# More buffers and later stages in the edge passes of a four-layer graph network

**Profile.** How to read it: one execution, slowest core, us unless ns; L and a number is a source line. 1 busy time by engine, 2 the same in 40 slices (tenths; PEclk the granted TensorE clock), 3 DMA queues, 4 the chain that set the end, 5 groups by cost and what they waited for, 6 DMA issues and landing times. The chain is left out here.

```text
span 9457.9 us, 113158 instructions
## 1 busy us (share of the span) xinstructions
PE 4895.7 (52%) x32954; PEld 4008.1 (42%) x32954; DVE 4442.4 (47%) x16073; ACT 1987.3 (21%) x4736; POOL 5296.7 (56%) x5311
## 2 busy tenths in 40 slices
PE   4566667765665653566664555555333334433322
PEld 3344444444555553555662444444233333322222
DVE  9656556655656555222333555555434433211113
ACT  9123223321111113111112111111222222211100
POOL 0345445536656553666664666664566665466665
PEclk9778878877878885555556767676666666755555
DMA  0111111125555552555553666665244443233333
GB/s 13 27 31 33 33 32 35 35 66 128 146 138 141 139 136 55 111 116 116 117 117 108 186 182 181 182 186 143 75 134 139 137 137 118 72 93 92 95 90 84
DMA packets 1304022, 992.26 MB, mean 105 GB/s; under 512 B 287713, under 2 KB 1192995, under 8 KB 1303411
## 3 DMA queue, kind: packets, MB, share of 16 engines
q0 software_dynamic: 183088, 354.04, 15.0%
q1 hardware_dynamic: 700995, 378.73, 14.3%
q10 hardware_dynamic: 419328, 252.26, 10.0%
HBM read 615.45 MB, written 368.89 MB: 104 GB/s over the span
## 5 line engine op out<-in xcount | busy, mean ns | idle before, releaser
L1000 POOL DMA_INDIRECT l_rows<-tab,by_src x1664 | 1670.3, 1004 | 1062.8 <-issue 454.8
L802 POOL DMA_INDIRECT sorted_dst<-pay,place_i x783 | 821.5, 1049 | 909.9 <-DVE place_i L725 694.1
L1000 POOL DMA_INDIRECT l_rows<-tab,by_dst x832 | 864.5, 1039 | 621.7 <-DVE l_val L1254 302.5
L1000 POOL DMA_INDIRECT l3a_rows<-tab,by_dst x832 | 803.8, 966 | 446.3 <-issue 235.2
L1000 POOL DMA_INDIRECT l3b_rows<-tab,by_dst x832 | 792.8, 953 | 432.8 <-issue 230.3
L1453 PE MATMUL l3b_ps_o<-l3b_rows,l3b_sel 128*128 128x128 f32 x1664 | 374.2, 404 | 823.2 <-DVE l3b_sel L1480 416.2
L1147 PE MATMUL l_ps_z<-l_win,l_sel_t 128*128 128x128 f32 x3328 | 763.9, 357 | 39.4 <-issue 21.0
L1193 ACT ACTIVATE l_sums<-l_ps_o 128x528 f32<-128x528 f32 (+1 forms) x416 | 256.5, 617 | 2106.4 <-remote 1218.9
L1453 PEld LDWEIGHTS l3b_ps_o<-l3b_rows,l3b_sel 128*128 128x128 f32 x1664 | 331.7, 300 | 866.2 <-issue 435.2
L1137 PE MATMUL l_ps_p<-ident,l_weight 16*128 16x16 f32 (+1 forms) x416 | 109.6, 264 | 1116.9 <-ACT l_weight L1199 734.8
L1480 DVE TENSOR_SCALAR l3b_sel<-iota,by_dst 128x128 f32<-128x128 f16 x832 | 183.0, 293 | 1011.1 <-remote 891.0
(11 more groups left out here) (428 smaller groups left out, 12867.2 us busy)
## 6 DMA issues: line engine op xcount, KB each, us to landing
parts<-l_sums ACTq DMA_DIRECT2D x416, 264.0 KB
l_win<-win SPq DMA_DIRECT2D x1664, 64.0 KB
parts<-l3a_sums SPq DMA_DIRECT2D x208, 512.0 KB
l_row<-slot_rows ACTq DMA_DIRECT2D x624, 128.0 KB
parts<-l_sums ACTq DMA_DIRECT2D x208, 272.0 KB
parts<-l3b_sums SPq DMA_DIRECT2D x208, 256.0 KB
low_bc<-lo_rows SPq DMA_DIRECT2D x194, 256.0 KB
l_rows<-tab,by_src POOLq DMA_INDIRECT x1664
```

What stands on the lines that cost most here:

```text
L802: pool.indirect_dma_start(sorted_dst, bass.IndirectOffsetOnAxis(ap=place_i[:, 4 * DST + s % 4, g:g + 1], axis=0), pay[:, col(s, g), :], No ...
L1000: pool.indirect_dma_start(rows[:, q, g, :], None, table, bass.IndirectOffsetOnAxis(ap=index[:, k * G + g:k * G + g + 1], axis=0))\
```

**Timings so far.**

| | us |
|---|---|
| median of 3 timed runs (9365.87 to 9413.9) | 9409.87 |
| profiled execution, its own time | 9459.66 |
| its span | 9457.9 |
| PE busy | 4895.7 (52%) |
| DVE busy | 4442.4 (47%) |
| ACT busy | 1987.3 (21%) |
| POOL busy | 5296.7 (56%) |

**Reference program.**

```python
# layer 0 (4 heads), dst with self loops; layer 2 is alike: 8 heads, dot product of Q and K, by src
e = leaky_relu(x_l[src] + x_r[dst], 0.2)
logits = einsum('ehc,hc->eh', e, att)
p = exp(logits - segment_max(logits, dst)[dst])
alpha = p / (segment_sum(p, dst)[dst] + 1e-16)
out = segment_sum(x_l[src] * alpha[:, :, None], dst)
# layer 1
e = exp(clip(leaky_relu(score_t[tgt_idx] + score_s[src_idx], 0.2), -2.0, 2.0))
attention = e / (segment_sum(e, tgt_idx)[tgt_idx] + 1e-09)
output = segment_sum(h[src_idx] * attention[:, None], tgt_idx)
# layer 3, twice
msg = (h[src] + rel_emb[etype]) @ Wn[l]
agg = segment_sum(msg, dst) * norm
```

**Modification.** In the attention passes the scans of group j move from turn j+2 to j+3 of VectorE's loop, the selections and values from turn j+3 to j+5, the weights' transpose and the sums on TensorE from turns j+3 and j+4 to j+4 and j+6. The score transposes get two PSUM banks instead of one, the values three buffers instead of two, and the sums are made in halves of two tiles in three banks. In the edge score pass the selection matrix for spreading is made a group earlier, the spreading matmuls stand one turn further ahead of the sums, and there are more buffers of windows, matrices and sums. In the sum passes the selection matrices get 8 or 4 buffers instead of 2 and the sums 8 or 3 PSUM banks; the type counts are made in halves with five banks. The ring of gathered rows stays as it is.

```diff
@@ -1051,6 +1051,8 @@
 WB = 4
 RB = 6
 OB = 4
+OP = 3
+VB = 3
...
-        val = kit.sb(f"{name}_val", [P, 2, G, w])
+        val = kit.sb(f"{name}_val", [P, VB, G, w])
...
-        ps_s = kit.ps(f"{name}_ps_s", [hg, P])
+        ps_s = [kit.ps(f"{name}_ps_s{i}", [hg, P]) for i in range(2)]
         ps_p = kit.ps(f"{name}_ps_p", [P, G, heads])
-        ps_o = [kit.ps(f"{name}_ps_o{i}", [P, 2, 512]) for i in range(2)]
+        ps_o = [kit.ps(f"{name}_ps_o{i}", [P, 2 * w]) for i in range(OP)]
...
-            for k in range(GROUPS + 4):
+            for k in range(GROUPS + 6):
                 if 0 <= k - 2 < GROUPS:
                     j = k - 2
                     pe.wait_ge(score_done, j + 1)
-                    wait_count(pe, diff_done, j)
-                    pe.transpose(ps_s, score[:, j % 2], c.ident[:]).then_inc(score_ps, 1)
-                if 0 <= k - 3 < GROUPS:
-                    j = k - 3
+                    wait_count(pe, diff_done, j - 1)
+                    pe.transpose(ps_s[j % 2], score[:, j % 2], c.ident[:]).then_inc(score_ps, 1)
+                if 0 <= k - 4 < GROUPS:
+                    j = k - 4
                     pe.wait_ge(exp_done, j + 1)
                     wait_count(pe, weight_done, j)
...
-                if 0 <= k - 4 < GROUPS:
-                    j = k - 4
+                if 0 <= k - 6 < GROUPS:
+                    j = k - 6
                     pe.wait_ge(val_done, j + 1)
-                    wait_count(pe, sums_done, j - 1)
-                    for g in range(G):
-                        mm = pe.matmul(ps_o[j % 2][:, g // 2, g % 2 * w:(g % 2 + 1) * w], sel[:, j % 3, g],
-                                       val[:, j % 2, g], start=True, stop=True)
-                    mm.then_inc(sums_ps, 1)
+                    for h in range(2):
+                        m = 2 * j + h
+                        wait_count(pe, sums_done, m - OP + 1)
+                        for i in range(2):
+                            mm = pe.matmul(ps_o[m % OP][:, i * w:(i + 1) * w], sel[:, j % 3, 2 * h + i],
+                                           val[:, j % VB, 2 * h + i], start=True, stop=True)
+                        mm.then_inc(sums_ps, 1)
...
+                if 0 <= k - 4 < GROUPS:
+                    j = k - 4
+                    act.wait_ge(weight_ps, j + 1)
+                    wait_count(act, sums_ps, 2 * (j - VB + 1))
+                    act.activation(val[:, j % VB, :, D:w], ps_p, ACT.Copy).then_inc(weight_done, 1)
+                if 0 <= k - 6 < GROUPS:
+                    j = k - 6
+                    wait_count(act, stored[j % OB], 16 * (j // OB))
+                    for h in range(2):
+                        m = 2 * j + h
+                        act.wait_ge(sums_ps, m + 1)
+                        act.activation(sums[:, j % OB, 2 * h:2 * h + 2].rearrange("p g w -> p (g w)"), ps_o[m % OP],
+                                       ACT.Copy).then_inc(sums_done, 1)
                 if 0 <= k - 3 < GROUPS:
                     j = k - 3
-                    act.wait_ge(weight_ps, j + 1)
-                    wait_count(act, sums_ps, j - 1)
-                    act.activation(val[:, j % 2, :, D:w], ps_p, ACT.Copy).then_inc(weight_done, 1)
-                if 0 <= k - 4 < GROUPS:
-                    j = k - 4
-                    act.wait_ge(sums_ps, j + 1)
-                    wait_count(act, stored[j % OB], 16 * (j // OB))
-                    act.activation(sums[:, j % OB].rearrange("p (i g) w -> p i (g w)", i=2),
-                                   ps_o[j % 2][:, :, 0:2 * w], ACT.Copy).then_inc(sums_done, 1)
-                if 0 <= k - 2 < GROUPS:
-                    j = k - 2
                     act.wait_ge(diff_done, j + 1)
                     wait_count(act, weight_ps, j - 1)
                     act.activation(weight[:, j % 2], diff[:, j % 2], ACT.Exp).then_inc(exp_done, 1)
...
-            for k in range(-1, GROUPS + 4):
+            for k in range(-1, GROUPS + 5):
                 if k + 1 < GROUPS:
                     j = k + 1
                     dve.wait_ge(row_in[j % RB], 16 * (j // RB + 1))
                     wait_count(dve, z_done, j - 1)
                     dve.tensor_single_scalar(sel_t[:, j % 2].rearrange("p g e -> p (g e)"), row[:, j % RB],
                                              c.lane[:, 0:1], ALU.is_equal).then_inc(sel_t_done, 1)
-                if 0 <= k - 2 < GROUPS:
-                    j = k - 2
+                if 0 <= k - 3 < GROUPS:
+                    j = k - 3
                     dve.wait_ge(score_ps, j + 1)
                     dve.wait_ge(run_in[j % RB], 16 * (j // RB + 1))
-                    dve.tensor_tensor_scan(prefix[:, j % 2], run[:, j % RB, 0:P], ps_s, -BIG, ALU.add, ALU.max)\
+                    dve.tensor_tensor_scan(prefix[:, j % 2], run[:, j % RB, 0:P], ps_s[j % 2], -BIG, ALU.add, ALU.max)\
...
-                if 0 <= k - 2 < GROUPS:
-                    j = k - 2
+                if 0 <= k - 3 < GROUPS:
+                    j = k - 3
                     dve.wait_ge(prefix_done, j + 1)
                     dve.tensor_tensor_scan(top[:, j % 2, ::-1], run[:, j % RB, P:2 * P][:, ::-1], prefix[:, j % 2, ::-1], -BIG,
                                            ALU.add, ALU.max).then_inc(top_done, 1)
-                if 0 <= k - 3 < GROUPS:
-                    j = k - 3
-                    wait_count(dve, sums_ps, j - 2)
+                if 0 <= k - 5 < GROUPS:
+                    j = k - 5
+                    wait_count(dve, sums_ps, 2 * (j - 2))
                     for g in range(G):
                         dve.tensor_single_scalar(sel[:, j % 3, g], c.iota16[:, 0:P],
                                                  slot[:, j * G + g:j * G + g + 1], ALU.is_equal)
-                if 0 <= k - 2 < GROUPS:
-                    j = k - 2
+                if 0 <= k - 3 < GROUPS:
+                    j = k - 3
                     dve.wait_ge(top_done, j + 1)
                     wait_count(dve, exp_done, j - 1)
-                    dve.tensor_tensor(diff[:, j % 2], ps_s, top[:, j % 2], ALU.subtract).then_inc(diff_done, 1)
-                if 0 <= k - 3 < GROUPS:
-                    j = k - 3
+                    dve.tensor_tensor(diff[:, j % 2], ps_s[j % 2], top[:, j % 2], ALU.subtract).then_inc(diff_done, 1)
+                if 0 <= k - 5 < GROUPS:
+                    j = k - 5
                     dve.wait_ge(weight_done, j + 1)
-                    dve.tensor_tensor(val[:, j % 2, :, 0:D].rearrange("p g (h d) -> p g h d", h=heads),
+                    dve.tensor_tensor(val[:, j % VB, :, 0:D].rearrange("p g (h d) -> p g h d", h=heads),
                                       rows[:, j % RING, :, v0:v0 + D].rearrange("p g (h d) -> p g h d", h=heads),
-                                      replicate(val[:, j % 2, :, D:w], 3, width), ALU.mult).then_inc(val_done, 1)
+                                      replicate(val[:, j % VB, :, D:w], 3, width), ALU.mult).then_inc(val_done, 1)
...
+    LAG, XB, TB1, SB, WB1, EB = 1, 2, 4, 4, 8, 3
...
         kit = Kit(nc, st)
         rows = kit.sb("l1_rows", [P, RING, G, w])
-        win = kit.sb("l1_win", [P, WB, G, 4])
+        win = kit.sb("l1_win", [P, WB1, G, 4])
         row = kit.sb("l1_row", [P, RB, G * P], F16)
-        sel_t = kit.sb("l1_sel_t", [P, 2, G, P])
-        sel = kit.sb("l1_sel", [P, 2, G, P])
+        sel_t = kit.sb("l1_sel_t", [P, TB1, G, P])
+        sel = kit.sb("l1_sel", [P, SB, G, P])
         e = kit.sb("l1_e", [P, 2, 3, G])
         weight = kit.sb("l1_weight", [P, 2, G])
         sums = kit.sb("l1_sums", [P, OB, G, w])
-        ps_x = [kit.ps(f"l1_ps_x{i}", [P, G, 4]) for i in range(2)]
-        ps_o = [kit.ps(f"l1_ps_o{i}", [P, 2, 512]) for i in range(2)]
+        ps_x = [kit.ps(f"l1_ps_x{i}", [P, G, 4]) for i in range(XB)]
+        ps_o = [kit.ps(f"l1_ps_o{i}", [P, 2, 512]) for i in range(EB)]
...
-            for k in range(GROUPS + 3):
+            for k in range(GROUPS + 3 + LAG):
                 if k < GROUPS:
-                    b = k % WB
+                    b = k % WB1
                     pe.wait_ge(sel_t_done, k + 1)
-                    pe.wait_ge(win_in[b], 16 * G * (k // WB + 1))
-                    wait_count(pe, add_done, k - 1)
+                    pe.wait_ge(win_in[b], 16 * G * (k // WB1 + 1))
+                    wait_count(pe, add_done, k - XB + 1)
                     for g in range(G):
-                        mm = pe.matmul(ps_x[k % 2][:, g], sel_t[:, k % 2, g], win[:, b, g], start=True, stop=True)
+                        mm = pe.matmul(ps_x[k % XB][:, g], sel_t[:, k % TB1, g], win[:, b, g], start=True, stop=True)
                     mm.then_inc(spread_done, 1)
-                if 0 <= k - 3 < GROUPS:
-                    j = k - 3
+                if 0 <= k - 3 - LAG < GROUPS:
+                    j = k - 3 - LAG
                     pe.wait_ge(sel_done, j + 1)
-                    wait_count(pe, sums_done, j - 1)
```

(93 more changed lines are left out.)

**After the run.** The kernel now needs 0.56% more time.

The changed kernel takes 9459.38 us (median of 35 runs, 9418.48 to 9547.7) against 9413.9 us (35 runs) for the kernel before: ratio 1.0056, 95% interval 1.0038 to 1.0074. It is slower by half a per cent, where 2.4% was forecast.

The account below looks back on a forecast made before the run. The prediction took GpSimd's gathers of neighbour rows to pace all five edge passes. From 9410 us it took 220 for relaxed chains and added 450 for lost cover, giving 9640 us, 8 in 10 between 9150 and 10250.

Parts of the forecast that it names:

- GpSimd's gathers pace the passes, and only its waits can be won.: Edge passes: 832 gathers each set the pace; only waits for values, 271.1 us in second attention pass's 1250, are winnable.
- Relaxed chains give 220 us back.: TensorE, VectorE, ScalarE: shorter catch-up after stalls saves 80 us per attention pass, 40 edge score, 10 per sum pass.
- The ring holds 8 groups, so later values mean 10 us less cover for each late landing, plus 450 us.: Attention passes: 18 late landings at 10 us cost 180 us each; edge score pass 90 us; plus 450 us together.
- The cover: Gathered groups issued beyond a late one in the attention passes: five before, three after, some 2 x 5 us less.
- a misread row: Last sum pass: ScalarE's idle 19.76 and 21.80 us, taken as proof that late landings of gathered rows are real.

**Why the prediction was wrong.**

The forecast was 9640 us, 2.4% slower; measured was 0.56% slower. The direction was right and for a wrong reason.

*"GpSimd's gathers pace the passes, and only its waits can be won."* The time of one gather hardly moved (1039 ns before and 1026 after in the first attention pass, 953 and 960 in the last sum pass), and the loss shows in GpSimd's waits for the values, 302.5 to 374.4 us in the first attention pass. That part holds.

*"Relaxed chains give 220 us back."* They gave nothing clear of noise beside the gathers. With the edge score and sum passes changed alone, the kernel takes 0.9985 of the time before (0.9966 to 1.0004), at most some 30 us. In the attention passes the wait for the transposed scores went away, and VectorE spent as long one instruction further on: 510 us of waits before, 523 after, in 1250 us of the second. With nearly all gathers of the attention passes and the last sum pass left out, the same change wins 31 us of 860 in the first attention pass, 25 of 257 in the sum pass and 1 of 828 in the second attention pass.

*"The ring holds 8 groups, so later values mean 10 us less cover for each late landing, plus 450 us."* This is the step that failed. The cover is worth nothing: with 10 and 9 slots in its attention passes the changed kernel took 1.0077 of the time before (1.0053 to 1.0100), and with 8 slots, on another chip, 1.0056 (1.0038 to 1.0074); and the kernel before with 6 slots took 0.9971. Nor do later values cost measurably: moved one turn, with the scan left early, they gave 1.0007 (0.9985 to 1.0030).

The step rested on a misread row. ScalarE sat idle 19.76 and 21.80 us before two of its copies early in the last sum pass, and this was taken for late rows. The timeline of TensorE in the same stretch of the kernel before says otherwise (start, duration, idle before and what ended it):

```profile
8161.23 2.05 PE L1453 MATMUL l3b_ps_o<-l3b_rows,l3b_sel 128*128 128x128 f32 x8 [2.40 <-DMA l3b_rows<-tab,by_dst]
8166.23 2.05 PE L1453 MATMUL l3b_ps_o<-l3b_rows,l3b_sel 128*128 128x128 f32 x8 [2.95 <-DMA l3b_rows<-tab,by_dst]
8171.33 2.05 PE L1453 MATMUL l3b_ps_o<-l3b_rows,l3b_sel 128*128 128x128 f32 x8 [3.05 <-DMA l3b_rows<-tab,by_dst]
8187.38 2.07 PE L1453 MATMUL l3b_ps_o<-l3b_rows,l3b_sel 128*128 128x128 f32 x8 [14.00 <-issue]
8209.77 2.08 PE L1453 MATMUL l3b_ps_o<-l3b_rows,l3b_sel 128*128 128x128 f32 x8 [20.32 <-DVE l3b_sel L1480]
```

The rows of the first three groups land in step, every 5 us, and TensorE starts each group at once (a group's four matmuls are eight records). The copies of the groups started at 8166.23 and 8171.33 come at 8186.44 and 8208.83. What is late is the signal that TensorE has finished. Over the 208 groups of this pass the copy starts a median 7.7 us behind the recorded end of the group's last matmul; with the gathers left out it is 0.04 us. And in that run the pass still issues its first 32 gathers: the copies of two groups that TensorE started while they went out are 16 us behind, and from the seventh group on no copy is more than 2 us behind.

The next two groups, started 22 us apart, are copied together:

```profile
8217.98 1.08 ACT L1463 ACTIVATE l3b_sums<-l3b_ps_o 128x512 f32<-128x512 f32 x2 [8.55 <-remote]
```

*What the runs show in its place.* The changed sum pass shows more of it, since TensorE may be eight groups ahead there. Its timeline:

```profile
8567.94 1.13 PE L1468 MATMUL l3b_ps_o<-l3b_rows,l3b_sel 128*128 128x128 f32 x8 [2.99 <-ACT l3b_sums L1482]
8572.27 2.05 PE L1468 MATMUL l3b_ps_o<-l3b_rows,l3b_sel 128*128 128x128 f32 x8 [3.20 <-issue]
...
8587.30 0.77 PE L1468 MATMUL l3b_ps_o<-l3b_rows,l3b_sel 128*128 128x128 f32 x2 [3.00 <-DMA l3b_rows<-tab,by_dst]
8589.85 0.37 PE L1468 MATMUL l3b_ps_o<-l3b_rows,l3b_sel 128*128 128x128 f32 x1 [1.79 <-issue]
8591.95 0.37 PE L1468 MATMUL l3b_ps_o<-l3b_rows,l3b_sel 128*128 128x128 f32 x1 [1.73 <-issue]
...
8603.16 0.37 PE L1468 MATMUL l3b_ps_o<-l3b_rows,l3b_sel 128*128 128x128 f32 x1 [3.13 <-issue]
8605.97 0.37 PE L1468 MATMUL l3b_ps_o<-l3b_rows,l3b_sel 128*128 128x128 f32 x1 [2.44 <-issue]
8608.06 0.37 PE L1468 MATMUL l3b_ps_o<-l3b_rows,l3b_sel 128*128 128x128 f32 x1 [1.72 <-issue]
8609.46 0.37 PE L1468 MATMUL l3b_ps_o<-l3b_rows,l3b_sel 128*128 128x128 f32 x1 [1.03 <-issue]
8610.15 0.37 PE L1468 MATMUL l3b_ps_o<-l3b_rows,l3b_sel 128*128 128x128 f32 x1 [0.33 <-issue]
```

ScalarE's copies and GpSimd's gathers in the same stretch:

```profile
8582.17 0.60 ACT L1482 ACTIVATE l3b_sums<-l3b_ps_o 128x512 f32<-128x512 f32 x1 [10.07 <-DMA parts<-l_sums]
8601.13 0.60 ACT L1482 ACTIVATE l3b_sums<-l3b_ps_o 128x512 f32<-128x512 f32 x1 [18.36 <-issue]
8611.64 2.26 ACT L1482 ACTIVATE l3b_sums<-l3b_ps_o 128x512 f32<-128x512 f32 x4 [9.91 <-DMA parts<-l_sums]
```

```profile
8605.08 0.95 POOL L1000 DMA_INDIRECT l3b_rows<-tab,by_dst  x1 [0.30 <-issue]
8611.82 0.95 POOL L1000 DMA_INDIRECT l3b_rows<-tab,by_dst  x1 [5.78 <-DMA parts<-l_sums]
```

From 8587 us on, TensorE's matmul records come one by one, 2.1 to 3.5 us apart. It has work, its rows and its selections; that a new record comes only when an old matmul leaves a full backlog is an inference. GpSimd issues gathers with hardly a pause until 8606.03. Then the spacing falls to 2.1, 1.4 and 0.7 us, and from 8611.64 on four groups are copied back to back. The signals of the first three stand in the trace at 8611.56, 8611.65 and 8611.74, 0.09 us apart, while the eight matmul records of a group are never started in less than 0.89 us in any of these passes. So the second and third of these groups can't have been computed between one signal and the next: they had been computed earlier, and their signals were held back. The changed pass has 45 pairs of signals under 0.5 us apart, the pass before 18. Whether the matmuls themselves also run slower beside the gathers is open.

The granted clock, 0.55 over the pass, allows a factor of two between its levels of 1.2 and 2.4 GHz and not ten. In the sum pass before with its gathers left out, 66 such matmuls take 8.96 us, 0.14 us each:

```profile
7051.21 8.96 PE L1453 MATMUL l3b_ps_o<-l3b_rows,l3b_sel 128*128 128x128 f32 x66 [0.26 <-DVE l3b_sel L1480]
```

The Trainium skill, page "Perfetto Trace Analysis", section "Tensor Engine Instruction (MATMUL, LD_WEIGHTS)", says that the end of a matmul in the profile is estimated and that the update of its semaphore comes only when PSUM has acknowledged; these traces agree, with the copies of the groups started at 8166.23, 8171.33 and 8567.94 coming 18, 35 and 32 us behind the recorded ends. The page "TensorE: Matmul & The Clock Gate", under "Architectural detail", gives TensorE a queue of 64; the single records begin with four groups of 8 matmuls and 8 weight loads not yet signalled as done, which is 64.

*The main cause of the measured outcome.* The kernel is 0.56% slower because VectorE's scan, with what follows it, moved a turn later in the attention passes: with their late scan the kernel took 1.0073 and 1.0082 of the time before, with the same buffers and the early scan 1.0018 and 1.0007. The rest of the change wins nothing, because beside the gathers TensorE's signals come late, and more buffers let the streams ask earlier for work that is reported no earlier. That the loss needs the gathers is shown by the run without them (one execution each), where the changed first attention pass is 31 us shorter and the second as long as before. Why the order with the early scan bears the late signals better stays open. Argued and not shown: the early scan makes VectorE wait in the middle of a turn, with other instructions left to run as soon as one signal comes; the late scan collects the waits at the start of a turn, where nothing can run. The longest wait of GpSimd for values does not decide it. It grew from 6.4 to 10.7 us in the first pass, but with the late scan and the values a turn earlier it was 5.5 us, and that kernel is as slow.

**What to carry to other kernels.**

Before adding buffers between two engines, see whether the work in them is reported finished when the profile draws it. Where an instruction waits for TensorE alone, a gap between the last recorded matmul and its start is a late signal, and more buffers did not shorten it here. Test a suspected lack of lead by taking slots away from the ring, which is as easy as adding them: here 6 slots did as well as 8. And measure each engine chain alone, without the gathers, since two chains of 860 and 1040 us made 1400 together.

**What was not expected of the hardware.**

While GpSimd issues indirect DMAs back to back (0.95 us each, 0.30 between), TensorE's signals that a group of matmuls is done come up to 39 us behind the recorded end of the last matmul, and the records of a full backlog come 2.1 to 3.5 us apart, where the same matmuls take 0.14 us each without gathers. Some 4 us after the last issue the spacing is down to 0.7 us, and held signals then arrive 0.09 us apart. Which resource holds them back is open: the runs took away the issue and the transfers of the gathers together. The DMA engines were busy for 0.34 of the pass with the delay and for 0.78 of it without, so it is not their load as a whole. The granted clock rose as well when the gathers went, from 0.81 to 0.98 in the first attention pass and from 0.56 to 0.92 in the last sum pass; TensorE was less often idle there (busy for 673 of 860 us against 840 of 1418, and for 220 of 257 against 373 of 1187).
